# Moving the residual add of an attention and feed-forward kernel from the attention's end to the feed-forward's start

## What was changed

Attention no longer loads x for the sum. ScalarE copies the projection from `psX` to `po` (four buffers), two pieces in each of the steps 4 to 7, and TensorE computes them in steps 3 to 6; `xmid` now holds the projection alone. The gate has 18 buffers instead of 16. The feed-forward loads x into `xs` and the projection into `pj` (one buffer, filled again once the add before has read it), and VectorE adds them in place ahead of the statistics.

```diff
-    NGATE = 16
+    NGATE = 18
+    NPO = 4
...
-                e.wait_ge(v_res, 8 * t + q + 1)
-                e.dma_start(out=xmid[rows, cols], in_=xr[q][:]).then_inc(d_st[q], 16)
+                e.wait_ge(a_po, 8 * t + q + 1)
+                e.dma_start(out=xmid[rows, cols], in_=po[q % NPO][:]) \
+                    .then_inc(d_st[q % NPO], 16)
...
-            def av_res(e, t, q):
-                e.wait_ge(d_xr[q], 16 * (t + 1))
-                e.wait_ge(p_op, 8 * t + q + 1)
-                e.tensor_tensor(out=xr[q][:], in0=xr[q][:], in1=psX[q % 2][:],
-                                op=ALU.add).then_inc(v_res, 1)
...
+            def aa_po(e, t, q):
+                k = 8 * t + q
+                e.wait_ge(p_op, k + 1)
+                if k >= NPO:
+                    e.wait_ge(d_st[q % NPO], 16 * (k // NPO))
+                e.copy(out=po[q % NPO][:], in_=psX[q % 2][:]).then_inc(a_po, 1)
...
+                    if 4 <= oc <= 7 and 1 <= t <= NT:
+                        for q in range(2 * (oc - 4), 2 * (oc - 3)):
+                            aa_po(e, t - 1, q)
...
-                        if tail and oc in (3, 4):
-                            q = 4 * (oc - 3) + 2 * half_
-                            ap_o(e, t - 1, q)
-                            ap_o(e, t - 1, q + 1)
...
+                    if tail and 3 <= oc <= 6:
+                        ap_o(e, t - 1, 2 * (oc - 3))
+                        ap_o(e, t - 1, 2 * (oc - 3) + 1)
...
+            pj = sb("pj", (128, D), F32, SB)
...
-                e.dma_start(out=xs[u % NXS][:], in_=xmid[u * 128:(u + 1) * 128, :]) \
+                e.dma_start(out=xs[u % NXS][:], in_=ap["x"][u * 128:(u + 1) * 128, :]) \
                     .then_inc(d_m[u % NXS], 16)
+
+            def b_proj(e, u):
+                if u:
+                    e.wait_ge(v_x, u)
+                e.dma_start(out=pj[:], in_=xmid[u * 128:(u + 1) * 128, :]) \
+                    .then_inc(d_pj, 16)
...
             def b_sync(e):
                 for u in range(min(NXS, NU)):
                     b_load(e, u)
+                b_proj(e, 0)
                 b_t1(e, 0)
                 for i in range(NU + 1):
+                    if i + 1 < NU:
+                        b_proj(e, i + 1)
                     if i + 1 < NU:
                         b_t1(e, i + 1)
                     if i < NU:
...
                 e.wait_ge(d_m[u % NXS], 16 * (u // NXS + 1))
+                e.wait_ge(d_pj, 16 * (u + 1))
+                e.tensor_tensor(out=x[:], in0=x[:], in1=pj[:], op=ALU.add)
+                e.drain().then_inc(v_x, 1)
                 e.bn_stats(out=bnst[:, 0:6], in_=x[:, 0:512])
```

More of the change, by code:

```diff
@@ L337, in build_nc @@
             mask = sb("mask", (128, 8 * SL), BF16, SA)
-            xr = [sb(f"xr{i}", (128, 512), F32, SA) for i in range(8)]
+            po = [sb(f"po{i}", (128, 512), F32, SA) for i in range(NPO)]
             logtw_t = sb("logtw", (K, T), F32, SA)
@@ L392, in build_nc @@
             g_ln = sem("g_ln")
-            d_xr = [sem(f"d_xr{i}") for i in range(8)]
-            d_st = [sem(f"d_st{i}") for i in range(8)]
+            d_st = [sem(f"d_st{i}") for i in range(NPO)]
             a_st = sem("a_st")
@@ L429, in build_nc @@
             p_op = sem("p_op")
-            v_res = sem("v_res")
+            a_po = sem("a_po")
             NG = 8 * NT
@@ L508, in a_sync @@
                 a_diag(e, 1)
-                for g in range(-3, NG + 5):
+                for g in range(-3, NG + 8):
                     t, oc = divmod(g, 8)
@@ L750, in a_vector @@
                         av_u(e, t - 1, 4 * (oc - 1) + 1)
-                    if tail and oc in (3, 4):
-                        for q in range(4 * (oc - 3), 4 * (oc - 3) + 2):
-                            av_res(e, t - 1, q)
                     if 0 <= g + 2 < NG:
@@ L766, in a_vector @@
                         av_u(e, t - 1, 4 * (oc - 1) + 3)
-                    if tail and oc in (3, 4):
-                        for q in range(4 * (oc - 3) + 2, 4 * (oc - 3) + 4):
-                            av_res(e, t - 1, q)
             def aa_stat(e, u):
@@ L978, in ap_sr @@
                 elif t:
-                    e.wait_ge(v_res, 8 * t)
+                    e.wait_ge(a_po, 8 * t)
                 e.matmul(psX[j % 2][:], sel_sb[:, j * 128:(j + 1) * 128], sr_sb,
@@ L985, in ap_o @@
                 if q >= 2:
-                    e.wait_ge(v_res, 8 * t + q - 1)
+                    e.wait_ge(a_po, 8 * t + q - 1)
                 else:
@@ L1064, in build_nc @@
             d_out = [sem(f"d_out{i}") for i in range(NXS)]
+            d_pj = sem("d_pj")
+            v_x = sem("v_x")
             v_h = sem("v_h")
@@ L1098, in wq_sync @@
             def wq_sync(e):
-                e.wait_ge(v_res, 8 * NT)
-                for q in range(8):
-                    e.wait_ge(d_st[q], 16 * NT)
+                e.wait_ge(a_po, 8 * NT)
+                for q in range(NPO):
+                    e.wait_ge(d_st[q], 16 * (8 // NPO) * NT)
                 e.wait_ge(g_car, NG)
```

## The computation

```python
h = layernorm(x) * (1 + ca) + sa
x = x + ga * attention(h)          # ends in  (y * x_gate) @ out_proj_w
h = layernorm(x) * (1 + cb) + sb
x = x + gb * ffn(h)                # rmsnorm, 8-bit activations, ternary w1,
                                   # gelu, the same again with w2
```

## Where the time went without the edit

| | |
|---|---|
| three timed runs | 2601.32, 2748.73, 2780.2 us |
| the profiled execution | 2601.53 us |
| its span | 2600.0 us |
| PE, DVE, ACT, POOL busy over the span | 79%, 75%, 53%, 31% |
| attention, 700 to 1189 us: DVE, PE, ACT busy | 431.8, 409.0, 388.2 of 489 us |
| its granted TensorE clock | 0.92 |
| feed-forward, 1820 to 2560 us: PE, DVE, ACT busy | 740.0, 567.4, 262.3 of 740 us |
| its granted TensorE clock | 1.00 |
| matmuls of w1 (L1477) and w2 (L1492) | 454.9 and 448.7 us busy |
| feed-forward transfers, issue to landing: `x_sb<-xmid`, `out<-x_sb`, `q2f<-q2h` | 3.2, 3.0, 6.7 us |

### One profiled run, no edit

The page is one execution under the profiler, slowest core; times in us unless marked ns, Lnnn a source line. Parts: engine busy times, 40 slices in busy tenths (PEclk is TensorE's granted clock), DMA queues, the critical chain, the costliest instruction groups (busy, mean ns, idle before and its releaser), DMA issues.

```text
span 2600.0 us, 30707 instructions; the slowest of 8 cores (2592.3 to 2600.0 us)
## 1 busy us (share of the span) xinstructions
PE 2058.8 (79%) x8370; PEld 883.4 (34%) x8370; DVE 1953.7 (75%) x2060; ACT 1389.7 (53%) x1550; POOL 804.1 (31%) x1538
## 2 busy tenths in 40 slices
PE   5827778878788887978897500279999999999998
PEld 0202333434333343433333200034444444444443
DVE  0236888898989989898999249877777777777773
ACT  0026787787878778687785144534333333333331
POOL 0014425152342514225000000144444444444441
PEclk9768888989898998989998655679999999999999
DMA  9731203122040322203012377123343333333432
GB/s 243 252 100 30 57 13 84 59 68 76 22 101 29 83 65 66 78 22 86 33 45 70 107 229 241 53 51 80 82 102 75 86 96 78 87 92 77 97 74 61
DMA packets 254889, 224.46 MB, mean 86 GB/s; under 512 B 206408, under 2 KB 206537, under 8 KB 250494
## 3 DMA queue, kind: packets, MB, share of 16 engines
q1 hardware_dynamic: 251662, 211.08, 30.4%
q0 software_dynamic: 3056, 11.40, 2.0%
HBM read 144.12 MB, written 33.57 MB: 68 GB/s over the span
## 4 chain that ended last, share of the span: by engine, by line
PE 58%; DVE 16%; DVEq 7%; DMA 6%; issue 5%; ACT 4%; ACTq 2%; SPq 1%; POOLq 1%; POOL 0%
PE psO L1492 17%; PE psH L1477 17%; PE psZg L935 5%; DVE So L697 5%; PE psX L990 4%; PE psQ L967 4%; DVE SC L685 2%; DMA wst<-w1T 2%; PE psX L980 2%; PE psZv L918 2%; DVE cv L663 2%; PE psZg L927 2%; DVEq L667 2%; DVEq L1148 2%; DMA wmh<-wmod 1%
## 5 line engine op out<-in xcount | busy, mean ns | idle before, releaser
L1477 PE MATMUL psH<-w1q,q1f 128*128 128x512 bf16 x2048 | 454.9, 383 | 61.8 <-ACTq L1453 33.9
L1492 PE MATMUL psO<-w2q,q2f 128*128 128x512 bf16 x2048 | 448.7, 380 | 7.0 <-DMA q2f<-q2h 7.0
L1451 ACT ACTIVATE h_act<-psH 128x1024 bf16<-128x1024 f32 x128 | 131.0, 1023 | 535.7 <-DVEq L1373 530.9
L1477 PEld LDWEIGHTS psH<-w1q,q1f 128*128 128x128 bf16 x2048 | 201.7, 99 | 309.8 <-issue 72.9
L697 DVE TENSOR_TENSOR_SCAN So<-mask,psm 128x2063 bf16<-128x2063 bf16 x64 | 285.3, 4458 | 13.2 <-issue 13.1
L1492 PEld LDWEIGHTS psO<-w2q,q2f 128*128 128x128 bf16 x2048 | 200.9, 98 | 249.6 <-issue 9.4
L967 PE MATMUL psQ<-sq,gs_sb 128*32 128x512 bf16 x512 | 174.7, 503 | 125.7 <-ACT sq L853 125.7
L935 PE MATMUL psZg<-zg,dg 128*128 128x512 f32 x512 | 247.8, 628 | 9.9 <-POOLq L549 9.7
L545 POOL COPY zv<-halo 128x3 f32<-128x3 f32 x64 | 20.4, 319 | 716.3 <-ACT zg L807 715.9
L1369 DVE SCALAR_TENSOR_TENSOR psH<-psH,cB,b1B 128x1024 f32<-128x1024 f32 x128 | 165.2, 1290 | 36.6 <-PE psH L1477 28.1
L1377 DVE TENSOR_REDUCE cB<-h_act 128x1 f32<-128x1024 bf16 x128 | 156.1, 1220 | 24.4 <-issue 24.4
(11 more groups left out here) (193 smaller groups left out, 3424.5 us busy)
## 6 DMA issues: line engine op xcount, KB each, us to landing
wmh<-wmod SPq DMA_DIRECT2D x16, 1536.0 KB, 32.0
x_sb<-x SPq DMA_DIRECT2D x32, 512.0 KB, 4.9
dg<-gdiag SPq DMA_DIRECT2D x64, 256.0 KB, 3.6
xr<-x SPq DMA_DIRECT2D x64, 256.0 KB, 7.6
xmid<-xr SPq DMA_DIRECT2D x64, 256.0 KB, 3.1
wst<-w1T SPq DMA_DIRECT2D x16, 1024.0 KB, 6.5
wst<-w2T SPq DMA_DIRECT2D x16, 1024.0 KB, 5.5
x_sb<-xmid SPq DMA_DIRECT2D x16, 512.0 KB, 3.2
```

The source lines that it names most:

```text
L1477: i = e.matmul(ph, q1f[:, fc * 128:(fc + 1) * 128], w1q[:, fc * FF + n0:fc * FF + n0 + 512], start=(fc == 0), stop=(fc == 7))
L1492: i = e.matmul(ph, q2f[:, fc * 128:(fc + 1) * 128], w2q[:, fc * D + nn * 512:fc * D + (nn + 1) * 512], start=(fc == 0), stop=(fc == 31))
```

## Measured

Slower: a run takes 11.1% more time than it did.

Four runs of the changed kernel took 2884.2 to 2971.3 us, and its profiled execution 2884.16 us against 2601.53 before. The ratio to the kernel before is 1.111, with a 95% interval of 1.107 to 1.115. Two of these four runs, and two of the three in the table ahead of the prediction, were in a slower state that this chip shows now and then whatever the kernel, and the ratio leaves them out, so its base is 2601.3 us and not the median of 2748.73.

A forecast was written before the change was run, and what follows sets the result against it. Attention was taken as busiest on VectorE, also held by ScalarE and TensorE; the feed-forward, TensorE-bound before, as bound by the late projection load. 2601.5 - 40 + 300 = 2861 us, raised to 2870 for the clock; range 2790 to 2970 us.

The forecast's parts named there:

- The queue: Feed-forward: the projection's load, behind transpose, store and load of x in SyncE's queue, lands near 13 us; loop 38.7 us.
- The other side: Feed-forward: load early enough for VectorE's slack, TensorE stays the bound, only attention's gain left, near 2560 us; faster 0.05.
- The attention's gain: Attention: VectorE loses 64 adds and the waits ahead, at most 81 us; half counted, 40 us gained.
- The feed-forward's loss: Feed-forward: loop 10.5 us over TensorE's 28.2; about 28 iterations pay in full, two in part: 300 us lost.
- the clock: Feed-forward: TensorE idle a quarter of the stage; a lower granted clock could add some us, so 2870 instead of 2861 us.

The follow-up runs named there:

- the early load: The changed kernel, but SyncE issues the load of projection i+2 ahead of the big transpose, store and load of x; 2558.1 us, ratio 0.981 to the kernel before.

## Review

### Why the prediction was right about the cause and short on the size

**The queue, right.** The changed kernel is slower because its new load stands in SyncE's in-order queue behind what ends the iteration, and so reaches VectorE late: 10.7 us in each of 31 iterations. The prediction said that the new load, behind a transpose, a store and the load of x that waits for that store, would be issued 8.4 us after the transpose, land near 13 us and let VectorE reach its first bias step on the product of w1 at 16.7 us. The trace after the change has 8.55, 12.9 and 16.1 us. From that step to the next transpose the prediction had 22.0 us (21.7 of VectorE's work and 0.3 to hand over, which its rows do not show and which was 0.2 here); in this iteration the whole was 22.5, so two small misses nearly cancel, and that its loop of 38.6 us is so near the 38.7 predicted is in part luck. That this is the main cause of the slower kernel is shown, not argued: with the same load issued ahead of the transpose, and the same add, the same bytes and one buffer, the kernel took 2558 us and not 2884, and its iterations 27.64 us and not 38.36. With the load directly behind the transpose it took 2785 us. So neither the single buffer nor the work of the add is the cause.

**The other side, right in its terms.** The prediction named a load of the projection early enough for VectorE's slack as the way to 2560 us. Issued ahead of the big transpose, the load was early enough, by some 2 us, and 2558 us was measured.

**The attention's gain, mis-sized.** The prediction took the 64 adds and the waits ahead of them as a bound of 81 us and halved it to 40. The first transpose of the feed-forward came 49.4 us earlier, and the attention's part alone took 2552 us, a ratio of 0.979. The halving was a guess about how far ScalarE and TensorE hold the step. The copies took 0.584 us each and not the 0.7 priced, and they wait little (26.3 us in all 64), with TensorE a step ahead and the work in four steps. With the projection and its copies back in two steps, and the early load, they waited 148.0 us and the kernel took 2661 us. With the copies on VectorE in four steps it took 2592 us, against 2558 us on ScalarE. How much of the missed 9 us each of these makes is not shown.

**The feed-forward's loss, mis-sized.** The prediction reckoned 300 us: a loop of 38.7 us, less 28.2 us for TensorE, in 28 full and two part iterations. Measured are 331 us, 10.7 in each of 31 intervals. Three things made the 300 too small. The base was read from the busy time of the matmuls (903.6 / 32 = 28.2), but the transposes of the kernel before are 27.67 us apart: a group of 64 matmuls shows 13.98 us busy and the next starts 13.81 us after it, so a period has to be read from two starts of the same instruction. That is 15 us in 28 iterations. The full iterations, those between the transposes at 1700.1 and 2792.2 us, took 39.0 us each and not 38.7, another 9 us; in four of the late ones the store held the load of x for 4.2 to 4.7 us and not 3.0. So 28 times 11.3 is 317 us, and the three others add 14, where the prediction had 6 for two.

**The total, and the step that failed.** The sum was 2601.5 us less 40 plus 300, 2861 us, and 9 us for the clock made it 2870. Measured were 49.4 less and 331.4 more, +282.6 us in the spans, and 2884.2 us in the fastest run. The term that failed is the feed-forward's loss, 31 us too small. The attention's gain was 9 us too small, which brought the total nearer to the measured one, and that is luck. The second failure is that the forecast is a total, and does not say which time before it is to be read against. It is 10.3% over the 2601.5 us that the sum began at, where 11.1% was measured, but only 4.4% over the table's median of 2748.73 us.

**The clock, a small term.** After the changed kernel's idle gap of 8.5 us TensorE's next 16 matmuls took 5.68 us; the same 16 take about 3.5 us (13.98 us for 64) without a gap. The granted clock was 0.62 from 2223.7 to 2229.2 us and 1.00 in the 13.7 us behind that; from 1840 to 2440 us it fell from 1.00 before the change to 0.88. Right behind the gap, the weight loads for these matmuls start 0.43 us apart, as the timeline after shows (start, duration, engine, line):

```profile
2224.94 0.15 PEld L1480 LDWEIGHTS psH<-w1q,q1f 128*128 128x128 bf16 x1 [0.28 <-issue]
...
2225.36 0.15 PEld L1480 LDWEIGHTS psH<-w1q,q1f 128*128 128x128 bf16 x1 [0.28 <-issue]
2225.79 0.15 PEld L1480 LDWEIGHTS psH<-w1q,q1f 128*128 128x128 bf16 x1 [0.28 <-issue]
```

0.427 us is 512 columns at 1.2 GHz, the lower of the two levels. The Trainium skill (TensorE: Matmul & The Clock Gate, the section Back-to-back issue gap) has N / 1.2 ns for a matmul of N columns on the cold clock: the trace agrees. It matters little, as the load and VectorE's work behind it bound the loop by then. In 17 of 24 iterations of the trace VectorE stood 0.2 to 1.5 us for the end of w2 or for GpSimd beside it, 14 us in all. How much of these the lower clock made was not tried by itself.

**Still open.** With only the feed-forward's part of the change the kernel took 2949 us, 17 us more than the 2932 that the loss of 331 us on 2601 gives. Its iterations were 0.43 us longer than with both parts, and the load landed in 4.7 us and not 4.4. No run tells why.

### What to carry to other kernels

The new load cost what stood ahead of it in its issuing queue, not what it moved. So find the predecessors of a new load and the last wait among them, and issue it in front of whatever waits for this iteration's output. Here that one move is worth 326 us of 2884. When work moves from a full engine to another, look at how far its producer runs ahead: with the early load, the same copies on ScalarE made the kernel 47 us faster than before (2558 against 2605 us) in four steps with TensorE a step ahead, and 58 us slower (2661 against 2603 us) in two steps without that lead.

### What the runs showed of the hardware

- A transpose held the queue that issued it for a large part of its time: 4.85 us from 6.7 us to landing for the 128x4096 one, 1.22 us of 3.1 us for the 128x1024 one, against 0.33 to 0.54 us for a plain transfer of 512 KB. The Trainium skill (DMA: Bandwidth & Descriptors, the section Issuing engines are not separate DMA queues) calls the time to initiate a DMA usually small relative to the DMA; for plain transfers the trace agrees (0.33 us of the 3.2 us to landing), for the big transpose it does not, and the measurement decides.
- The lower clock came behind gaps of 5 us too. In the run with the load directly behind the transpose, TensorE stood idle 5.0 us and its next 16 matmuls took 5.71 us; the granted clock over them was 0.61, and 1.00 in the 13.6 us behind them.
- A load issued 0.42 us behind another one cost it little over 1 us: 512 KB landed in 4.4 us (median, 3.5 at best), and the load of x in the kernel before, with none just ahead of it, took 3.2 us.
